# An adaLN network with 16 experts: expert tiles one at a time in four stages, 31 result scatters, and moved work in the shared part

### What is the reference?

```python
def _L0_ffn_ref(hidden_states, router_w, gate_up_proj, down_proj, ...):
    logits = hidden @ router_w.T
    top_vals, top_idx = jax.lax.top_k(logits, K)          # K = 1, 16 experts
    scores = ...set(top_vals)                             # -inf elsewhere
    scores = jax.nn.sigmoid(scores)
    routed_in = hidden[None, :, :] * scores.T[:, :, None]
    gate_up = jnp.einsum('nth,nhf->ntf', routed_in, gate_up_proj)
    gate, up = jnp.split(gate_up, 2, axis=-1)
    routed_out = jnp.einsum('ntf,nfh->nth', up * silu(gate), down_proj)
    expert_sum = routed_out.sum(axis=0)
    shared = silu(hidden @ shared_gate_w.T) * (hidden @ shared_up_w.T) @ shared_down_w.T
    return shared + expert_sum

x = x + ga * attention_0(h)
h = layernorm(x) * (1 + cb) + sb
x = x + gb * _L0_ffn_ref(h, ...)
# layer 1: modulation, block-sparse attention, FP4 feed-forward
```

### Which lines change?

Tiles pass the expert stage singly, in four stages instead of six steps of pairs; the loads still bring two tiles each. The stage runs over LIVE = 31 tiles, the most that 2048 tokens in 16 experts can fill, and so there are 31 result scatters. VectorE makes the first two gated products of the shared network before the last batch's sums. TensorE makes the layer-1 modulation columns behind the second shared chunk, no longer behind the first, and VectorE reads them after the third. ScalarE scales half of the routed rows right after the score, and VectorE reads the tile totals from PSUM where it copied them first.

```diff
@@ -42,11 +42,11 @@
 FT = SF // P
 GR = 128
 GPT = P // GR
-GT = 2
+LOAD = 2
 CAP = 32
 NGRAN = CAP * GPT
 SLOTS = CAP * P
-NGROUP = CAP // GT
+LIVE = (TOK + E * (P - 1)) // P
 ROW = P + 1
 PADS = 4 * P
...
         sh_silu = [r.take(512) for _ in range(2)]
         et = lambda dt=F32: r.take(E * NT, dt).rearrange("p (e t) -> p e t", e=E)
-        logit, is_top, tie, rank_in, total, upto, slot_of, picked = (et() for _ in range(8))
+        logit, is_top, tie, rank_in, upto, slot_of, picked = (et() for _ in range(7))
         onehot = et()
         onehotb = et(BF16)
...
         past = past.rearrange("p (i e) -> p i e", i=NGRAN)
         expert_f, expert_c = r.take(NGRAN), r.take(NGRAN)
-        ex_y = r.take(CAP * P).rearrange("p (g t e) -> p g t e", g=NGROUP, t=GT)
+        ex_y = r.take(CAP * P).rearrange("p (t e) -> p t e", t=CAP)
         slot_in = r.take(CAP * ROW).rearrange("p (t e) -> p t e", t=CAP)
         slot_token = slot_in[:, :, P:ROW].bitcast(I32)
-        slot_T, ex_silu, ex_act, ex_T = ([r.take(GT * P).rearrange("p (t e) -> p t e", t=GT) for _ in range(2)]
-                                         for _ in range(4))
+        slot_T, ex_silu, ex_act, ex_T = ([r.take(P) for _ in range(2)] for _ in range(4))
 
         r = Region()
@@ -947,6 +946,10 @@
             dve_next_stats(dve, NB - 2)
             dve_normalise(dve, NB - 1)
             dve_gate(dve, NB - 1)
+            dve.wait_ge(l0["o_read"], NB)
+            dve.sem_inc(moe["sh_out"], 1)
+            dve_shared_gated(dve, 0, 0)
+            dve_shared_gated(dve, 0, 1)
             dve_next_stats(dve, NB - 1)
 
 
@@ -1076,7 +1079,8 @@
         def dve_slots(dve, part_):
 
             m = moe
-            n = [6 + (0, 7, 12)[part_]]
+            n = [6 + (0, 6, 11)[part_]]
+            total = ps_nat[1][:, 256:512].rearrange("p (e t) -> p e t", e=E)
 
             def step(ins):
                 n[0] += 1
@@ -1086,8 +1090,6 @@
             v = lambda a: a.rearrange("p (e t) -> p e t", e=E)
             if part_ == 0:
                 dve.wait_ge(m["count_mm"], 1)
-                step(dve.tensor_copy(total, v(ps_nat[1][:, 256:512])))
-
                 step(dve.tensor_tensor_scan(upto.rearrange("p e t -> p (e t)"), not_first.rearrange("p e t -> p (e t)"),
                                             total.rearrange("p e t -> p (e t)"), 0.0, ALU.mult, ALU.add))
 
@@ -1122,16 +1124,14 @@
         def pool_return(pool):
 
             m = moe
-            for i in range(NGROUP):
-                pool.wait_ge(m["y"], i + 1)
-                for k in range(GT):
-                    t = GT * i + k
-                    pool.indirect_dma_start(y_dram, bass.IndirectOffsetOnAxis(ap=slot_token[:, t, :], axis=0),
-                                            ex_y[:, i, k, :], None, bounds_check=TOK - 1, oob_is_err=False).then_inc(m["y_stored"], 16)
-            pool.wait_ge(m["y_stored"], 16 * CAP)
+            for t in range(LIVE):
+                pool.wait_ge(m["y"], t + 1)
+                pool.indirect_dma_start(y_dram, bass.IndirectOffsetOnAxis(ap=slot_token[:, t, :], axis=0),
+                                        ex_y[:, t, :], None, bounds_check=TOK - 1, oob_is_err=False).then_inc(m["y_stored"], 16)
+            pool.wait_ge(m["y_stored"], 16 * LIVE)
 
         def sp_routed(sp):
-            sp.wait_ge(moe["y_stored"], 16 * CAP)
+            sp.wait_ge(moe["y_stored"], 16 * LIVE)
             for c in range(NCHUNK):
                 sp.dma_start(routed[:, 4 * c:4 * c + 4, :],
                              y_dram[512 * c:512 * (c + 1), :].rearrange("(t p) e -> p t e", p=P)).then_inc(s_x[c], 16)
@@ -1190,6 +1190,7 @@
                     pe_h_transpose(pe, 2)
                     pe_h_transpose(pe, 3)
                     pe_router(pe)
+                if c == 1:
                     pe.wait_ge(l0["misc_read"], MISC["wo", NB - 1, 0] + 1)
                     pe_mod_columns(pe, 1)
 
@@ -1199,22 +1200,28 @@
                 for f in range(FT):
                     act.wait_ge(m["up_mm"], 4 * c + f + 1)
                     act.activation(sh_silu[f % 2], ps_t[f % 2][:, 0:512], ACT.Silu).then_inc(m["sh_silu"], 1)
-                    if c == 1:
-                        act_scale(act, f)
+                    if c == 1 and f < 2:
+                        act_scale(act, 2 + f)
                 if c == 0:
                     act_hT_out(act, 2)
                     act_hT_out(act, 3)
                     act_score(act)
+                    act_scale(act, 0)
+                    act_scale(act, 1)
+
+        def dve_shared_gated(dve, c, f):
+            m = moe
+            dve.wait_ge(m["sh_silu"], 4 * c + f + 1)
+            dve.wait_ge(m["down_mm"], 4 * c + 1)
+            dve.tensor_tensor(shT[f], sh_silu[f % 2], ps_t[f % 2][:, 512:1024], ALU.mult).then_inc(m["sh_act"], 1)
+            dve.wait_ge(m["sh_act"], 4 * c + f + 1)
+            dve.sem_inc(m["up_read"], 1)
 
         def dve_shared(dve):
             m = moe
 
             def gated(c, f):
-                dve.wait_ge(m["sh_silu"], 4 * c + f + 1)
-                dve.wait_ge(m["down_mm"], 4 * c + 1)
-                dve.tensor_tensor(shT[f], sh_silu[f % 2], ps_t[f % 2][:, 512:1024], ALU.mult).then_inc(m["sh_act"], 1)
-                dve.wait_ge(m["sh_act"], 4 * c + f + 1)
-                dve.sem_inc(m["up_read"], 1)
+                dve_shared_gated(dve, c, f)
 
             def result(c):
                 dve.wait_ge(m["down_mm"], 4 * c + 5)
@@ -1222,14 +1229,10 @@
 
             last = LN1_TURNS - 1
             ln1_fold(dve, last, 2 * TPB)
-            dve.wait_ge(l0["o_read"], NB)
-            dve.sem_inc(m["sh_out"], 1)
-            gated(0, 0)
             ln1_normalise(dve, NB - 2)
             ln1_normalise(dve, NB - 1)
-            gated(0, 1)
+            gated(0, 2)
             ln1_modulate(dve, NB - 2, 2)
-            gated(0, 2)
             gated(0, 3)
             result(0)
             dve_pick(dve)
@@ -1239,13 +1242,13 @@
             dve_slots(dve, 1)
             gated(1, 2)
             gated(1, 3)
-            dve_mod_scales(dve, 1)
             result(1)
             dve_slots(dve, 2)
             for f in range(FT):
                 gated(2, f)
                 dve_ffn_up_weights(dve, f)
             result(2)
+            dve_mod_scales(dve, 1)
             dve_mod_gates(dve, 1)
             for f in range(FT):
                 gated(3, f)
@@ -1255,89 +1258,76 @@
 
         def in_stages(stages):
 
-            for s in range(NGROUP + max(d for d, _ in stages)):
+            for s in range(LIVE + max(d for d, _ in stages)):
                 for d, stage in stages:
-                    if 0 <= s - d < NGROUP:
+                    if 0 <= s - d < LIVE:
                         stage(s - d)
 
-        A_BANK = [ps[:, i, 0:GT * P].rearrange("p (t e) -> p t e", t=GT) for i in (0, 1)]
-        G_BANK = [ps[:, i, :].rearrange("p (t f) -> p t f", t=GT) for i in (2, 3)]
-        B_BANK = [ps[:, i, 0:GT * P].rearrange("p (t e) -> p t e", t=GT) for i in (4, 5)]
-        Y_BANK = [ps[:, i, 0:GT * P].rearrange("p (t e) -> p t e", t=GT) for i in (6, 7)]
+        A_BANK = [ps[:, i, 0:P] for i in (0, 1)]
+        G_BANK = [ps[:, i, 0:2 * F] for i in (2, 3)]
+        B_BANK = [ps[:, i, 0:P] for i in (4, 5)]
+        Y_BANK = [ps[:, i, 0:P] for i in (6, 7)]
 
         def sp_experts(sp):
             m = moe
             sp.wait_ge(m["scattered"], 16 * NT)
-            for t in range(NGROUP):
-                if t >= 4:
-                    sp.wait_ge(m["tA_mm"], t - 3)
-                sp.dma_start(slot_in[:, GT * t:GT * t + GT, :],
-                             slot_dram[t * GT * P:(t + 1) * GT * P, :].rearrange("(t p) e -> p t e", p=P))\
-                    .then_inc(m["slot_in"][t % 4], 16)
+            for g in range(CAP // LOAD):
+                if g >= 4:
+                    sp.wait_ge(m["tA_mm"], LOAD * (g - 3))
+                sp.dma_start(slot_in[:, LOAD * g:LOAD * g + LOAD, :],
+                             slot_dram[g * LOAD * P:(g + 1) * LOAD * P, :].rearrange("(t p) e -> p t e", p=P))\
+                    .then_inc(m["slot_in"][g % 4], 16)
 
         def pe_experts(pe):
             m = moe
             numbers = {}
 
-            def weights_of(w, t, k, i):
-                return w[:, ds(numbers[t][GPT * k + i], 1), :].rearrange("p n f -> p (n f)")
-
             def t_in(t):
-                pe.wait_ge(m["slot_in"][t % 4], 16 * (t // 4 + 1))
+                g = t // LOAD
+                if t % LOAD == 0:
+                    pe.wait_ge(m["slot_in"][g % 4], 16 * (g // 4 + 1))
                 if t >= 2:
                     pe.wait_ge(m["slot_T"], t - 1)
-                for k in range(GT):
-                    mm = pe.transpose(A_BANK[t % 2][:, k, :], slot_in[:, GT * t + k, 0:P], ident[:])
-                mm.then_inc(m["tA_mm"], 1)
+                pe.transpose(A_BANK[t % 2], slot_in[:, t, 0:P], ident[:]).then_inc(m["tA_mm"], 1)
 
             def gate_up(t):
```

(42 more changed lines are left out.)

### Where does the old version spend its time?

One profiled execution on the slowest core, in us unless ns is written; L12 is line 12 of the kernel. 1 busy time (PEld: TensorE's weight loads), 2 busy tenths in 40 slices (PEclk: granted clock), 3 DMA queues, 4 the chain that ended last, 5 costly groups with the idle time before them and its releaser, 6 DMA issues.

```text
span 510.1 us, 10733 instructions
## 1 busy us (share of the span) xinstructions
PE 393.5 (77%) x4190; PEld 258.2 (51%) x4190; DVE 294.3 (58%) x636; ACT 220.3 (43%) x425; POOL 164.1 (32%) x228
## 2 busy tenths in 40 slices
PE   3787999999999996999899840057799843676755
PEld 2453655555555554846579730034566631354544
DVE  6553566776677315358746703652577842678871
ACT  4411565666566642352124440034454325666641
POOL 4620001054235435006607875200001113355532
PEclk9957699999999998789979985557799975989985
DMA  5413220111122193001133002000000000000000
GB/s 150 61 23 47 32 38 27 49 50 32 41 68 51 49 322 92 0 1 36 51 101 104 32 13 82 0 1 1 3 4 4 4 2 1 0 5 18 21 21 22
DMA packets 21720, 21.13 MB, mean 41 GB/s; under 512 B 3015, under 2 KB 16075, under 8 KB 21672
## 3 DMA queue, kind: packets, MB, share of 16 engines
q1 hardware_dynamic: 20136, 18.35, 14.5%
q0 software_dynamic: 1536, 2.12, 1.2%
HBM read 12.80 MB, written 6.34 MB: 38 GB/s over the span
## 4 chain that ended last, share of the span: by engine, by line
PE 53%; DVE 14%; POOL 10%; issue 9%; ACT 8%; DMA 4%; SPq 1%; DVEq 0%; ACTq 0%; POOLq 0%
PE ps L755 13%; PE ps L804 6%; PE ps L746 6%; POOL routed L1129 3%; PE ps L1304 3%; POOL slots L1119 3%; PE ps L1476 2%; PE ps L1164 2%; DVE arena L1999 2%; PE ps L1490 1%; DVE arena L1995 1%; DVE arena L1990 1%; ACT arena L1931 1%; DMA arena<-arena 1%; ACT arena L1570 1%
## 5 line engine op out<-in xcount | busy, mean ns | idle before, releaser
L902 DVE TENSOR_REDUCE arena<-ps 128x2 f32<-128x512 f32 x128 | 82.9, 688 | 52.0 <-PE ps L746 51.6
L746 PE MATMUL ps<-arena 32*128 32x256 f32 x512 | 90.0, 434 | 2.8 <-DVE arena L902 1.6
L967 ACT ACTIVATE arena<-ps 128x512 f32<-128x512 f32 x128 | 69.6, 594 | 50.6 <-PE ps L755 50.6
L755 PE MATMUL ps<-arena 32*128 32x256 f32 x512 | 81.9, 415 | 0.9 <-ACT arena L738 0.9
L755 PEld LDWEIGHTS ps<-arena 32*128 32x128 f32 x512 | 53.6, 192 | 26.9 <-issue 19.2
L746 PEld LDWEIGHTS ps<-arena 32*128 32x128 f32 x512 | 57.1, 200 | 9.0 <-DVE arena L902 3.8
L1129 POOL DMA_INDIRECT routed<-arena x32 | 34.2, 1068 | 24.3 <-DVE arena L1368 16.4
L804 PE MATMUL ps<-arena 128*9 128x256 f32 (+1 forms) x512 | 40.3, 388 | 0.0
L1673 POOL TENSOR_TENSOR x<-x,arena 128x256 f32<-128x256 f32 x8 | 5.8, 724 | 84.2 <-DVE arena L1640 84.2
L1164 PE MATMUL ps<-hT,weights 128*128 128x512 f32 x64 | 32.8, 647 | 0.0
L327 PE MATMUL ps<-ident,xn 128*128 128x128 f32 x16 | 5.4, 446 | 32.3 <-DVE xn L313 32.2
(11 more groups left out here) (284 smaller groups left out, 808.7 us busy)
## 6 DMA issues: line engine op xcount, KB each, us to landing
arena<-arena SPq DMA_DIRECT2D x34, 64.0 KB
slots<-zeros SPq DMA_DIRECT2D x8, 258.0 KB, 8.2
arena<-slots SPq DMA_DIRECT2D x16, 129.0 KB, 2.3
bc<-mod_rows SPq DMA_DIRECT2D x8, 256.0 KB, 3.1
weights<-in_wgu SPq DMA_DIRECT2D x8, 256.0 KB, 3.8
x<-in_x SPq DMA_DIRECT2D x4, 256.0 KB, 4.6
weights<-in_wdn SPq DMA_DIRECT2D x2, 512.0 KB, 7.9
arena<-routed SPq DMA_DIRECT2D x4, 256.0 KB, 3.7
```

Source lines behind the costliest of these rows:

```text
L746: return pe.matmul(NAT_BANK[(4 * group + j) % 3][:, qt * SEQ:(qt + 1) * SEQ], qp[32 * r_:32 * r_ + 32, b // 2, g, at + qt * P:at + (qt + 1 ...
L755: return pe.matmul(T_BANK[(4 * group + r_) % 3][:, kt * SEQ:(kt + 1) * SEQ], kp[32 * r_:32 * r_ + 32, b // 2, g, at + kt * P:at + (kt + 1) ...
L902: dve.tensor_reduce(by_head[:, :, NAT_ROWS[j], g2], NAT_BANK[fill % 3].rearrange("p (t k) -> p t k", t=TPB), AX_X, ALU.max).then_inc(s["na ...
L967: act.activation(prob[fill % 8], T_BANK[fill % 3], ACT.Exp, scale=SCALE).then_inc(s["exp"], 1)
```

### How long did it take before?

| what | value |
|---|---|
| time, median of 3 runs | 510.12 us (508.95 to 511.62) |
| profiled execution, its own time | 512.22 us |
| profiled execution, span | 510.1 us |
| mean granted TensorE clock | 0.86 |
| busy: TensorE matmul, VectorE, ScalarE, GpSimd | 77%, 58%, 43%, 32% |
| chain that ended last | TensorE 53%, VectorE 14%, GpSimd 10%, issue 9%, ScalarE 8% |

### What happened to the run time?

Run time went down by 2.6%.

The changed kernel takes 497.37 us (median of 4 runs, 493.57 to 500.7) against 510.87 us of the kernel before: ratio 0.9736, 95% interval 0.9688 to 0.9784, so 13.5 us less. Its profiled execution took 493.57 us with a span of 491.5 us and a mean granted clock of 0.904 (before: 512.22, 510.1 and 0.86). The profiled executions are the slower end of one kernel and the faster end of the other; the gap between them, 18.6 us, is wider than the gap of the medians.

A forecast was written before the change was run, and what follows sets the result against it. The prediction took GpSimd's back-to-back scatters to bound the last stretch. An earlier expert start (3.7 us) plus the experts' own gain (6.3 us) summed to 10 us saved, giving 500.0 us, range 496.5 to 505.5.

The forecast's parts named there:

- The start of the experts: Router path and shared network before the expert stage: the expert stage starts 3 to 4 us sooner, 3.7 in the sum.
- the two early products: VectorE before the last batch's sums: two products fit in its idle time, starting near 193.5 instead of 196.71, worth about 3 us.
- the copy of the tile totals: VectorE in the front: no longer copying the totals gives 0.4 us.
- the moved modulation columns: TensorE, between the shared result's chunks: the columns cost back about 1 us, though 2.55 us leave the router's path.
- The experts: Expert stage with single tiles in four stages: first scatter sooner after the first transpose, plus one scatter less, 6.3 us.
- fill (5 forecast): Expert stage, first transpose to first scatter: 5 us shorter than 11 us, as the first result needs about half the TensorE work.
- behind it (1.3 forecast): GpSimd's result scatters after the first one: one scatter less gives 1.3 us.
- GpSimd's scatters bound the expert stage and the matrix work is ahead of them: Last stretch, 266.99 to 309.63: scatters run back to back, 1.375 us apart on average, with matrix work ahead.
- Slower by a low clock, 516 us: Tile loop: TensorE gaps keep its clock low, 31 steps of 1.9 us cost some 16 us more; slower had chance 0.06.

### Why was the prediction right?

It said 500.0 us with a range of 496.5 to 505.5, and the kernel takes 497.37. The main cause is shown: the changed stretch, from the end of attention to the last routed scatter, is 11.2 us shorter (118.8 to 107.6 us; 10.0 against a second execution of the old kernel), of a total of 13.5. Three terms make it up: the experts start 5.4 us sooner, the pipeline of the expert stage fills 4.6 us faster from its first transpose to its first result scatter, and 31 scatters in place of 32 with what stands around them give 1.2. With the single-tile loop alone the stretch is 5.3 us shorter, with the moved work in front alone 7.7. By the stretch alone the kernel would take 499.6 us; that it took 2.3 us less was not forecast.

- *The start of the experts, forecast 3 to 4 us sooner (3.7 in the sum).* Right in mechanism, mis-sized: 5.4 us. The forecast's own parts do not give the 3.7: 3 for the two early products and 0.4 for the copy of the tile totals, less 1 that the moved modulation columns cost, are 2.4. The shared result came 4.1 us sooner after attention. With the columns, the row scaling and the totals copy put back it came 3.3 us sooner, so these three moves did not cost time there but won about 0.8 us, although VectorE did wait 1.1 us behind the moved columns, as forecast. The remaining 1.3 us were missed because the start was counted from the shared result alone: in the kernel before that was copied by 254.5 us, and the first transposes, at 256.04, waited for the loaded slots. With the three moves put back the slots were last again and the start lost 1.9 us. A part of the 5.4 us goes with the clock, which the forecast did not price: from attention to the start of the experts the mean granted clock was 0.88 and 0.89 in the two executions of the old kernel and 0.94 in all four with the whole new front; the columns took 2.55 us at 0.50 and 1.24 us at 1.00.
- *The experts, forecast 6.3 us.* Measured 4.6 of fill (5 forecast) and 1.2 behind it (1.3 forecast). Of the fill's gain 3.2 us show at full clock too, where pairs filled in 8.63 us and single tiles in 5.46. The rest is what a low clock costs: the pairs lost 2.3 us by it before the change, the single tiles 0.85 after it, both at a mean of 0.73. Why the clock is low in some fills and not in others is open; it was 0.73 to 1.00 with the same new front. Behind the new front alone, whose fill ran at full clock, the tile loop is worth 3.5 us, behind the old one 5.3.
- *GpSimd's scatters bound the expert stage and the matrix work is ahead of them.* This held before the change and no longer holds after it. Four steps make the loop take 1.3 us per tile, next to the scatters' 1.29. With half of the scatters left out the stretch lost only 2.5 us, where a stage bound by scatters alone would have lost up to 19. With single tiles spread over six steps in place of four the matrix work ends 6.8 us sooner after the first transpose and the end moves by 0.7 us, within what two executions of one kernel differ by. So this part of the forecast came out partly by luck: the two limits are equal, where it took the scatters alone to set the end.
- *Slower by a low clock, 516 us.* Did not happen: in the expert stage the clock was low in the fill alone, where one gate and up product took 1.10 us at a mean of 0.57. It was 1.00 through the 36.7 us from the first result scatter to the last tile, where that product took 0.69 us:

```profile
251.87:288.60 36.73, 34.16 (x165) 21.95 (x164) 19.02 (x83) 12.30 (x55) 27.84 (x29) 1.00 0.23 67
```

- *What the forecast left out.* Some 2 to 3.5 us of the 13.5 lie outside the stretch. In the profiles, attention's last gate product stood at 192.8 to 194.1 us in the three executions of kernels that make the first gated products behind the last sums, and at 187.9 to 191.5 in the five that make them in front, though the instructions up to there are the same. The granted clock between 10 and 50 us was 0.75 to 0.79 in the three and 0.81 to 0.90 in the five. Why the clock falls so is open; that it comes with the change was not shown. Three more executions of the kernel with the tile loop alone took 500.7 to 506.6 us at mean clocks of 0.884 to 0.877, its profiled one 509.6 at 0.869, so the time of one kernel moves by 8.9 us, more than the two groups lie apart. A second execution of the old kernel moved the mark by 1.1 us, to the late side. The Trainium skill, "TensorE: Matmul & The Clock Gate", Part 1, says that how many matmuls run at the lower clock differs between runs of one kernel. The 1.1 us agree with that; it does not explain the split into three and five.

### What carries over to other kernels?

When two chains meet at a start, count a gain from the one that ended last, and check what the other then allows: here the early products gave 3.5 of 5.4 us, and the rest came only when other moves took the slots out of the way too. A tile loop beside a fixed pitch needs to be just faster than the pitch; past that, only its fill and its tail count; single tiles in place of pairs took 4.3 to 4.6 of 10.95 us off the fill at a low clock here, and 3.2 of 8.63 at full clock. Look at the granted clock in a stretch before its gain is put down to a change. Subtract the stretches that no changed instruction touches before comparing two profiles: of 18.6 us between the spans here, 7.4 lay there.

### What did the runs show of the hardware?

In all eight profiles an indirect scatter of GpSimd that starts while VectorE runs a long operation with both inputs in SBUF ends only behind that operation. VectorE's long multiplication and addition (128x2048, both inputs in SBUF) in the changed kernel, behind the last result copy:

```profile
288.61 0.29 DVE L1358 COPY arena<-ps 128x128 f32<-128x128 f32 x1 [0.29 <-PE ps L1316]
288.82 2.28 DVE L1145 TENSOR_TENSOR arena<-arena,bc 128x2048 f32<-128x2048 f32 x1
291.13 2.29 DVE L1147 TENSOR_TENSOR x<-x,arena 128x2048 f32<-128x2048 f32 x1
```

They end at 291.10 and 293.42 us; the last two scatters, which start at 289.61 and 292.26 and take 2.35 and 2.02 us in place of 0.98, end at 291.96 and 294.28, each 0.86 us later. In the kernel before the pair of operations ends at 290.68 and 293.01 and the scatters at 291.54 and 293.87, again 0.86 us, and in the other six profiles it is 0.85 to 0.86. The Trainium skill, "SBUF — State Buffer", section "SBUF: two separate sides", says that a VectorE operation with two SBUF inputs locks a pair of SBUF ports, which VectorE and GpSimd share, for the whole instruction, against a GpSimd operation that reads SBUF. The traces agree with that if GpSimd reads SBUF for the scatter, where the kernel keeps its row numbers; which of its steps waits no run here shows. In the changed kernel the held scatters are the last two and by their lengths delay the end by 1.37 + 1.04 = 2.4 us, in the kernel before by 1.66 + 1.04 = 2.7 us; moving the two operations was not tried.
